# Fixed-expert tiles: weights stationary in the first product, features on partitions, and transposes two tiles ahead

## The edit

For the fixed tiles the first product now has the weights stationary and the transposed input moving, in 8 products of 128 columns (two passes each as before), so that its result has features on partitions: the bias enters as a scalar per partition in ScalarE's Gelu and VectorE's operation (two pieces each), and neither the bias product nor the gated transposes are needed. The 13 other tiles are computed as before. For all tiles the transpose of the gathered input, and its copy, stand two tiles ahead instead of one. The selection matrix of the fixed tiles is no longer built, and some loads share a semaphore.

```diff
-            pool.tensor_scalar(sel[:, 0:E], rte[:, C_TILE:C_TILE + E].unsqueeze(2).to_broadcast([P, E, P]),
-                               rte[:, C_SELROW:C_SELROW + 1], None, ALU.is_equal).then_inc(sel_base, 1)
...
             def gate(i):
...
-                nc.scalar.activation(gel_r[:, i % 2], ps[:, 4 + i % 2, F:2 * F], ACT.Gelu).then_inc(ge_done, 1)
+                if i >= E:
+                    nc.scalar.activation(gel_r[:, i % 2], ps[:, 4 + i % 2, F:2 * F], ACT.Gelu).then_inc(ge_done, 1)
+                    return
+                for j in range(FC):
+                    ins = nc.scalar.activation(gel_r[:, i % 2, j * P:(j + 1) * P],
+                                               ps[:, 4 + i % 2, F + j * P:F + (j + 1) * P], ACT.Gelu,
+                                               bias=mult[:, (E + i) * FC + j:(E + i) * FC + j + 1])
+                ins.then_inc(ge_done, 1)
...
             tile_in(0)
+            tile_in(1)
             for i in range(NT):
                 gate(i)
-                if i + 1 < NT:
-                    tile_in(i + 1)
+                if i + 2 < NT:
+                    tile_in(i + 2)
...
+            def gated_features(i):
+                dve.wait_ge(ge_done, i + 1)
+                if i >= 2:
+                    dve.wait_ge(y2_mm, i - 1)
+                for j in range(FC):
+                    ins = nc.vector.scalar_tensor_tensor(
+                        aT[:, i % 2, j], ps[:, 4 + i % 2, j * P:(j + 1) * P],
+                        mult[:, (2 * E + i) * FC + j:(2 * E + i) * FC + j + 1],
+                        gel_r[:, i % 2, j * P:(j + 1) * P], ALU.add, ALU.mult)
+                ins.then_inc(a_done, 1)
...
             for i in range(NT):
-                if i >= 1:
+                if i > E:
                     gated_in(i - 1)
-                gated(i)
+                if i < E:
+                    gated_features(i)
+                else:
+                    gated(i)
                 if i >= 2:
                     tile_out(i - 2)
...
                 o = ps[:, 4 + i % 2, :]
+                if i < E:
+                    for half_at in (F, 0):
+                        for j in range(FC):
+                            at = half_at + j * P
+                            for c in range(DC):
+                                col = e * WC + c * 2 * F + at
+                                last = mm(o[:, at:at + P], wres[:, col:col + P], xT[:, i % 2, c], c == 0, c == DC - 1)
+                    last.then_inc(f1_mm, 1)
+                    return
                 mm(o, sel[0:BIAS_ROWS, i], bias_t[:, :], True, False)
...
             def second(i, e):
-                pe.wait_ge(at_done, i + 1)
+                if i < E:
+                    pe.wait_ge(a_done, i + 1)
+                else:
+                    pe.wait_ge(at_done, i - E + 1)
...
             tile_transposed(0)
+            tile_transposed(1)
             for i in range(NT):
...
                 first(i, experts_of[i])
-                if i + 1 < NT:
-                    tile_transposed(i + 1)
-                if i >= 1:
+                if i + 2 < NT:
+                    tile_transposed(i + 2)
+                if i > E:
                     gated_transposed(i - 1)
                 if i >= 2:
                     second(i - 2, experts_of[i - 2])
```

More of the change, by code:

```diff
@@ L193, in vit_tower_kernel @@
         stage = stage_mem[:, :].rearrange("p (e n) -> p e n", e=NS)
-        mult = sb("mult", [P, E * FC])
+        mult = sb("mult", [P, E * 3 * FC])
         bias_f = sb("bias_f", [BIAS_ROWS, 2 * F])
@@ L255, in vit_tower_kernel @@
         ld_qkv = [sem(f"ld_qkv{i}") for i in range(3)]
-        ld_mlp, ld_gate, ld_b2 = sem("ld_mlp"), sem("ld_gate"), sem("ld_b2")
+        ld_mlp, ld_b2 = sem("ld_mlp"), sem("ld_b2")
         ld_sh = [sem(f"ld_sh{e}") for e in range(NS)]
         ld_w = [sem(f"ld_w{e}") for e in range(EARLY)]
-        ld_mult, ld_bias, ld_rte = sem("ld_mult"), sem("ld_bias"), sem("ld_rte")
+        ld_rte = sem("ld_rte")
         ld_xg = [sem(f"ld_xg{j}") for j in range(NXG)]
@@ L282, in vit_tower_kernel @@
         y_mm, y_done = sem("y_mm"), sem("y_done")
-        scaled, sel_base, sel_over, bias_done, bias_step = (
-            sem(n) for n in ("scaled", "sel_base", "sel_over", "bias_done", "bias_step"))
+        scaled, sel_over, bias_done, bias_step = (
+            sem(n) for n in ("scaled", "sel_over", "bias_done", "bias_step"))
         xr_mm, xr_out = sem("xr_mm"), sem("xr_out")
@@ L362, in _ @@
             sp.dma_start(f2v[:, :], fc2_v).then_inc(ld_mlp, 16)
-            sp.dma_start(gw[:, :], gate).then_inc(ld_gate, 16)
+            sp.dma_start(gw[:, :], gate).then_inc(ld_mlp, 16)
             sp.dma_start(b2_sb[:, :], b2).then_inc(ld_b2, 16)
@@ L367, in _ @@
                 sp.dma_start(stage[:, e], shared[:, e]).then_inc(ld_sh[e], 16)
-            sp.dma_start(bias_f[:, :], bias1).then_inc(ld_bias, 16)
-            sp.dma_start(mult[:, :], mults).then_inc(ld_mult, 16)
+            sp.dma_start(bias_f[:, :], bias1).then_inc(ld_rte, 16)
+            sp.dma_start(mult[:, :], mults).then_inc(ld_rte, 16)
             sp.dma_start(rte[:, :], rtes).then_inc(ld_rte, 16)
@@ L475, in _ @@
                 times_mult(stage[:, e, W1C:WC], stage[:, e, WC + 2 * FC:WC + 3 * FC])
-            pool.wait_ge(ld_bias, 16)
+            pool.wait_ge(ld_rte, 48)
             pool.tensor_copy(bias_t[:, :], bias_f[:, :]).then_inc(bias_step, 1)
@@ L488, in _ @@
             pool.wait_ge(bias_done, 2)
-            pool.wait_ge(ld_rte, 16)
             pool.tensor_copy(tri_bf[:, :], rte[:, C_TRI:C_TRI + P]).then_inc(tri_done, 1)
-            pool.tensor_scalar(sel[:, 0:E], rte[:, C_TILE:C_TILE + E].unsqueeze(2).to_broadcast([P, E, P]),
-                               rte[:, C_SELROW:C_SELROW + 1], None, ALU.is_equal).then_inc(sel_base, 1)
-            pool.wait_ge(ld_mult, 16)
             for e in range(E):
@@ L937, in select @@
                     nc.vector.match_replace(rep[:, t], top[:, t], lg[:, t], -2.0).then_inc(top_done, 1)
-                dve.wait_ge(ld_rte, 16)
+                dve.wait_ge(ld_rte, 48)
                 dve.wait_ge(top_done, 2 * TT + 1)
@@ L1094, in _ @@
             add_input(1)
+            def gated_features(i):
[8 more added lines that the diff above has]
+                ins.then_inc(a_done, 1)
             def gated(i):
                 dve.wait_ge(ge_done, i + 1)
-                if i >= 2:
-                    dve.wait_ge(at_mm, i - 1)
+                if i >= E + 2:
+                    dve.wait_ge(at_mm, i - E - 1)
                 nc.vector.tensor_tensor(a_r[:, i % 2], ps[:, 4 + i % 2, 0:F], gel_r[:, i % 2],
@@ L1103, in gated_in @@
             def gated_in(i):
-                dve.wait_ge(at_mm, i + 1)
-                if i >= 2:
-                    dve.wait_ge(y2_mm, i - 1)
+                dve.wait_ge(at_mm, i - E + 1)
+                dve.wait_ge(y2_mm, i - 1)
                 nc.vector.tensor_copy(aT[:, i % 2].rearrange("p f s -> p (f s)"),
@@ L1394, in mlp_out @@
                     mm(ps[:, MO_BANK + c, 0:HT], f2v[:, c * P:(c + 1) * P], z2[:, n]).then_inc(mo_mm, 1)
-            pe.wait_ge(ld_mlp, 64)
+            pe.wait_ge(ld_mlp, 80)
             first_low(0)
@@ L1426, in logits @@
                 pe.wait_ge(ln3.aff, NH * DC)
-                pe.wait_ge(ld_gate, 16)
                 for t in range(TT):
@@ L1546, in first @@
                     pe.wait_ge(a_done, i - 1)
-                if i == 0:
+                if i == E:
                     pe.wait_ge(bias_done, 2)
-                    pe.wait_ge(sel_base, 1)
-                if i == E:
                     pe.wait_ge(sel_over, 1)
@@ L1563, in gated_transposed @@
                 pe.wait_ge(a_done, i + 1)
-                if i == 1:
+                if i == E:
                     pe.wait_ge(rs_out, 3)
-                if i >= 2:
-                    pe.wait_ge(at_done, i - 1)
+                if i >= E + 2:
+                    pe.wait_ge(at_done, i - E - 1)
                 for f in range(FC):
@@ L1671 @@
     arrays["experts"] = np.concatenate([np.concatenate(weights(e), axis=1) for e in range(NS, NE)])
-    arrays["mults"] = np.concatenate([columns(mult[e]) for e in range(NS, NE)], axis=1)
+    arrays["mults"] = np.concatenate([columns(v) for v in
+                                      (*mult[NS:], *b1[NS:, F:], *b1[NS:, :F])], axis=1)
     bias1 = np.zeros((BIAS_ROWS, 2 * F), f32)
```

## The program it belongs to

```python
comb = jnp.zeros((T, E), xt.dtype).at[jnp.arange(T)[:, None], topk_idx].add(topk_w)   # E = 15, top 3
h = jnp.einsum('td,efd->etf', xt, fc1_w) + fc1_b[:, None, :]
xh, g = (h[..., :F], h[..., F:])                                                     # F = 256
a = jax.nn.gelu(g, approximate=False) * xh * geglu_mult[:, None, :]
yexp = jnp.einsum('etf,edf->etd', a, fc2_w) + fc2_b[:, None, :]
y = jnp.einsum('etd,te->td', yexp, comb)
...
return (y + ys).reshape(s, b, d)
```

## Where the time went without the edit

| | before |
|---|---|
| time, median of 3 (range) | 267.6 us (267.08 to 267.91) |
| profiled execution: time | 267.6 us |
| profiled execution: span | 265.5 us |
| TensorE busy | 228.4 us, 86% |
| GpSimd busy | 140.9 us, 53% |
| VectorE busy | 114.5 us, 43% |
| ScalarE busy | 85.2 us, 32% |
| granted TensorE clock, mean | 0.94 |
| tile stage, first gather to last scatter's start | 144.4 to 243.9 us |

### Profiler output for the unedited kernel

One profiled execution on the slowest core, in us unless ns is written; L12 is line 12 of the kernel. 1 busy time (PEld: TensorE's weight loads), 2 busy tenths in 40 slices (PEclk: granted clock), 3 DMA queues, 4 the chain that ended last, 5 costly groups with the idle time before them and its releaser, 6 DMA issues.

```text
span 265.5 us, 4234 instructions
## 1 busy us (share of the span) xinstructions
PE 228.4 (86%) x1452; PEld 158.6 (60%) x1452; DVE 114.5 (43%) x299; ACT 85.2 (32%) x193; POOL 140.9 (53%) x161
## 2 busy tenths in 40 slices
PE   8994999888978999999999899999999999992000
PEld 5761776677765776787778456666666666661000
DVE  1071523699834221544696033333333333342066
ACT  1010546467737745247200311112222211130010
POOL 0000036576227999996001868777777777746000
PEclk9996899999999999999999899999999999998555
DMA  6999999920029800002000304445545546634612
GB/s 209 343 222 225 388 365 412 400 78 0 2 75 417 341 0 2 0 2 81 15 9 2 104 15 75 83 74 85 82 79 81 79 79 85 81 44 52 160 62 72
DMA packets 16366, 33.06 MB, mean 124 GB/s; under 512 B 2586, under 2 KB 11531, under 8 KB 16060
## 3 DMA queue, kind: packets, MB, share of 16 engines
q1 hardware_dynamic: 10972, 25.48, 28.4%
q0 software_dynamic: 5376, 7.34, 17.6%
HBM read 26.31 MB, written 6.50 MB: 124 GB/s over the span
## 4 chain that ended last, share of the span: by engine, by line
PE 71%; DMA 12%; DVE 5%; ACT 4%; SPq 3%; issue 3%; ACTq 0%; POOLq 0%
PE ps L312 63%; DMA fac_mem<-vblk 6%; DMA acc_dram<-ln_mem,dest_i 4%; PE ps L1536 2%; PE ps L1320 2%; PE ps L1569 2%; DMA stage<-acc_dram 1%; ACT pair_mem L616 1%; ACT pair_mem L622 1%; DMA patches_sb<-x_dram,gather_i 1%; SPq L351 1%; SPq L350 1%; ACT xn L552 1%; DVE stats L1139 1%; DVE ln_mem L1137 1%
## 5 line engine op out<-in xcount | busy, mean ns | idle before, releaser
L312 PE MATMUL ps<-wres,cT 128*128 (+2 forms) x224 | 81.4, 486 | 0.8 <-DVE cT L1107 0.8
L511 POOL DMA_INDIRECT acc_dram<-ln_mem,dest_i x28 | 44.2, 1578 | 16.3 <-DVE ln_mem L1114 14.9
L312 PEld LDWEIGHTS ps<-wres,cT 128*128 128x128 f32 x224 | 40.3, 190 | 19.8 <-issue 14.5
L502 POOL DMA_INDIRECT patches_sb<-x_dram,gather_i x28 | 27.7, 990 | 28.9 <-DVE dest L1067 20.7
L1107 DVE COPY cT<-ps 128x256 f32<-128x256 f32 x28 | 11.9, 425 | 51.6 <-PE ps L1569 51.6
L700 ACT ACTIVATE h<-ps 128x256 f32<-128x256 f32 x28 | 10.8, 384 | 71.2 <-PE ps L312 68.7
L325 POOL TENSOR_TENSOR wres<-wres,cst_sb 128x148 f32<-128x148 f32 x24 | 9.9, 440 | 39.7 <-DVE wres L787 37.3
L470 POOL TENSOR_SCALAR wres<-wres,mult 128x256 f32<-128x256 f32 x30 | 27.0, 928 | 0.0
L312 PE MATMUL ps<-h,stage 128*128 128x296 f32 x64 | 17.6, 415 | 0.0
L1536 PEld LDWEIGHTS ps<-cst_sb,patches_sb 128*128 128x128 f32 x56 | 7.9, 142 | 14.8 <-issue 14.3
L1114 DVE TENSOR_SCALAR ln_mem<-ps,tab 128x256 f32<-128x256 f32 x28 | 13.6, 484 | 4.6 <-PE ps L312 1.7
(11 more groups left out here) (176 smaller groups left out, 370.8 us busy)
## 6 DMA issues: line engine op xcount, KB each, us to landing
wres<-experts SPq DMA_DIRECT2D x15, 768.0 KB, 15.2
wres<-ut SPq DMA_DIRECT2D x3, 768.0 KB, 11.4
patches_sb<-patches SPq DMA_DIRECT2D x6, 288.0 KB, 4.9
stage<-shared SPq DMA_DIRECT2D x2, 771.0 KB, 17.4
acc_dram<-zrow SPq DMA_DIRECT2D x1, 1536.0 KB, 23.1
stage<-acc_dram SPq DMA_DIRECT2D x2, 512.0 KB, 4.2
tok_w_sb<-tok_w SPq DMA_DIRECT2D x6, 128.0 KB, 3.8
cst_sb<-csts SPq DMA_DIRECT2D x1, 537.0 KB, 6.9
```

The source lines that it names most:

```text
L312: return nc.tensor.matmul(o, w, x, start=start, stop=stop)
L502: pool.indirect_dma_start(out=xg[:, i % NXG], out_offset=None, in_=x_dram[:, :], in_offset=bass.IndirectOffsetOnAxis(ap=gather_i[:, i:i + ...
L511: pool.indirect_dma_start(out=acc_dram[:, :], out_offset=bass.IndirectOffsetOnAxis(ap=dest_i[:, i:i + 1], axis=0), in_=ys[:, i % NYS], in_ ...
```

## Forecast, written ahead of the run

GpSimd and the gathers were to bind before TensorE: the two-tile loop, 0.2 to 0.3 us above 3.24 a tile, adds about 5.5 us, the first scatter comes about 1.6 us earlier, net about +4: 271.5 us, range 267.3 to 275.5.

## Timing with the edit

Run time went up by 5.0%.

| | before | changed |
|---|---|---|
| time, median of 12 runs (range) | 268.74 us (265.68 to 271.46) | 283.13 us (279.34 to 286.48) |
| ratio to before, 95% interval | | 1.0505 (1.045 to 1.056) |
| profiled execution: time / span | 267.6 / 265.5 us | 282.15 / 280.1 us |
| first gather to last scatter's start | 144.44 to 243.90 us, 99.5 | 145.27 to 260.38 us, 115.1 |
| scatter 0 to scatter 21 | 68.0 us, 3.24 a tile | 82.5 us, 3.93 a tile |

What follows compares the result with a forecast made beforehand.

Steps and rivals of the forecast that it cites:

- TensorE's own work falls by about 5 us: Fixed tiles: without bias product and gated transposes, TensorE needs about 2.9 us a tile, 5 us less over 15 tiles.
- GpSimd can't go below 3.17 us a tile, and so TensorE's gain doesn't arrive: Tile stage: a scatter and a gather cost GpSimd 3.17 us a tile; it and the gathers bind before TensorE.
- The loop now spans two tiles and exceeds 3.24 us a tile: Tile stage, scatter to second scatter behind: 6.9 us, 3.46 a tile (last 13: 3.57), about 5.5 us over some 21 scatters.
- About 3.0 us to its landing: Loop term: from a gather's issue to its landing, read off the first gather; steady ones taken as hardly quicker.
- 0.48 us for VectorE: Loop term: VectorE's time between the second product and the 0.28 us to the scatter.
- The first scatter comes 1.6 us earlier: Start of the tile stage: second product 0 is reached sooner, so the first scatter goes about 1.6 us earlier.
- The way to the other side, 264.5 us by gathers that land in 2.6 us: Rival: loop falls under GpSimd's 3.17 us a tile, end 3 us earlier; chance of faster by over 0.3%: 0.15.

## Looking back

### Why the direction was right and the size was not

**Main cause of the measured outcome.** The change puts the transposes of gathered rows two tiles ahead in TensorE's order, while the ring of gather buffers keeps six places and a gather is issued only behind a scatter. That closes a loop of two tiles: scatter i, gather i+6, transpose of tile i+6, second product i+2, scatter i+2. It took 7.9 us on average, 3.93 us a tile, above the 3.24 us at which TensorE ran the tiles before. Shown from three sides: with this part alone the kernel before took 281.5 us, ratio 1.051, as much as with the whole change (283.1 us, ratio 1.051), its tile stage 12.0 of the 15.6 us longer; the change without this part took 266.2 us, ratio 0.995; and the whole change with eight gather buffers took 262.5 us, ratio 0.975.

**TensorE's own work falls by about 5 us (right).** With eight buffers a fixed tile took 2.87 us on TensorE instead of 3.24; 15 tiles make 5.6 us. There TensorE never waited in the steady tiles, so the saving reached the end: that kernel was 5.7 us faster than the kernel before on the same chip (262.5 against 268.3 us). Sixteen narrow pieces of the first product went at 0.11 us each, like the 30 weight loads of the slot table's product before the tile stage (3.42 us), from which the forecast took the figure.

**GpSimd can't go below 3.17 us a tile, and so TensorE's gain doesn't arrive (right on the pace, not in general on the gain).** With the transposes one tile ahead, scatters came 3.19 us apart, GpSimd had only 0.30 us ahead of each transfer, and the kernel gained 0.5% only: the gain of TensorE is lost there, not in the narrow products. With eight buffers GpSimd kept the same 3.19 us, but the gathers in hand let TensorE run ahead, and the gain arrived.

**The loop now spans two tiles and exceeds 3.24 us a tile (right in kind, too small).** The forecast summed a round, from a scatter to the second one behind it: 6.9 us for fixed tiles and 7.1 for the last 13, which makes 5.5 us more over 21 scatters; the 21 scatters took 82.5 us instead of 68.0, which is 14.5 us. Two terms were mis-sized:

- "About 3.0 us to its landing" was taken from the first gather, which had an empty queue. Behind a scatter it was 3.47 us on average (3.34 in the fixed tiles, 3.63 in the others). 0.47 us over 10.5 rounds is 4.9 us. The forecast had noted the scatter's data ahead in the queue and then added nothing for it; that this data is what delays the gather isn't shown, as no run took it away.
- "0.48 us for VectorE" left out what stands ahead of the scaling. The gating of a fixed tile now writes directly the buffer that the second product reads, so it has to wait for that product, and it took 0.61 us ahead of the scaling. Over the 6.5 rounds of fixed tiles that is about 4 us. With the scaling put ahead of the gating on VectorE, the changed kernel took 278.1 us, ratio 1.036 instead of 1.051, which is 3.9 us of 268; its tile stage was 3.4 us shorter.

Both add to 8.9 us, against the 9.0 by which 14.5 exceeds 5.5. By groups: fixed tiles 3.98 us where 3.46 was forecast, the others 3.89 where 3.57 was, and in the others, which have no such gating, the longer landing alone (0.63 us a round) makes up the 0.32.

The Trainium skill, page "DMA: Bandwidth & Descriptors", section "Anatomy of one DMA — SWDGE (gpsimd) path", puts a transfer issued by GpSimd at about 2.0 us fixed plus its bytes at 436 GB/s. For the 128 KB of a gather that is an estimate of 2.3 us. The traces don't agree for these row-wise gathers: in the changed kernel no transpose started less than 2.76 us after its gather's issue, counted from the start of GpSimd's instruction (0.99 us long), and the measurement decides.

**The first scatter comes 1.6 us earlier (wrong).** It came 14.47 us after the first gather, 14.19 before. Second product 0 was reached only 0.3 us sooner (157.32 us, 12.05 behind the first gather; 12.36 before), and from there to the scatter it took 0.6 us more, with the gating ahead of the scaling again. Two things held the product back. The transpose of tile 1 now stands ahead of the first product of tile 0 and waited 1.12 us for its gather, so that this product began 5.06 us after the first gather instead of 4.21. And the first Gelu started at 153.82 us, 1.5 us after the end of that product, and TensorE's third product waited 0.74 us for the gating behind it. Why this Gelu was late isn't settled (below). All this adds 1.9 us to what was forecast. The lines of the changed kernel:

```profile
150.05 0.44 PE L1552 MATMUL ps<-cst_sb,patches_sb 128*128 128x128 f32 x2 [1.12 <-DMA patches_sb<-x_dram,gather_i]
150.33 1.95 PE L312 MATMUL ps<-cT,wres 128*128 128x128 f32 x16
...
153.82 0.63 ACT L700 ACTIVATE h<-ps,mult 128x128 f32<-128x128 f32 x2 [2.91 <-remote]
...
155.24 2.02 PE L312 MATMUL ps<-cT,wres 128*128 128x128 f32 x16 [0.74 <-DVE cT L1105]
...
157.32 1.03 PE L312 MATMUL ps<-wres,cT 128*128 128x256 f32 x4
```

**The way to the other side, 264.5 us by gathers that land in 2.6 us (did not come).** No transpose found its gather landed that soon: the least was 2.76 us. The time it names was reached another way, by a longer ring.

So 271.5 us was forecast from 3.9 us of loss; the loss was about 14. The step that failed is the sum of the loop, in which the landing was too short by about 5 us over the stage and VectorE's gating, about 4 us, was left out; the late start adds about 2 us. The last six scatters took 0.9 us longer, and outside the tile stage 1.1 us came back.

### What to carry to other kernels

Moving a consumer ahead in an in-order engine takes that distance out of the ring of buffers that feeds it: what counts is the number of tiles around the loop (buffers, less the distance of the consumer ahead of the instruction that lets the next load be issued), and the time round the loop divided by it is a floor on the tile time. Before looking further ahead, write that loop down, with the landing time measured behind other transfers on the same queue and with everything that stands ahead of each step in its engine's order; add buffers by as many as the look-ahead grows. A saving on the engine that decides is worth only the distance to the next one, here 0.05 us a tile to GpSimd's 3.19 us, unless prefetched tiles carry it over, as with eight buffers here. Looking further ahead had a small gain of its own: TensorE ran a fixed tile in 2.87 us with the transposes two tiles ahead and eight buffers, in 3.06 with one tile ahead, where the first product began just behind ScalarE's copy (copy to 178.39, product 178.49 us).

### What the runs showed of the hardware

- Equal gathers of 128 KB, issued 1.88 to 1.89 us after the start of a scatter in each case, were followed by their transposes after 2.76 to 4.62 us in the changed kernel, in no simple order, where TensorE had waited for most of them.
- GpSimd left 0.30 us idle ahead of an indirect transfer that had nothing to wait for; with 1.58 and 0.99 us for the two that makes 3.17 us for a tile. Two kernels of this case ran at 3.19 (transposes one tile ahead, and eight buffers); the kernel before ran at 3.24, set by TensorE.
- A float32 weight load shows 0.19 us in the trace, but 16 in a row took 1.86 us (0.116 each) with products of 128 columns between them, and the 16 products took 1.79 us up to the next instruction, where four of 512 columns took 1.72: float32 products of 128 columns cost 4% more per column than those of 512. The Trainium skill, page "TensorE: Matmul & The Clock Gate", section "LDWEIGHTS (loading the stationary operand)", gives a weight load as its columns over 1.2, in ns, 107 for 128: the pace in the row agrees roughly, the 190 ns of the single records don't.
- In the changed kernel the first Gelu of the tile stage began 1.5 us after its input was complete, with a releaser that the profile doesn't know; so it did, 1.5 us late, in the kernel with scaling ahead of gating. With transposes one tile ahead it began at once (0.04 us), and with eight buffers 0.4 us after its product, which itself ran slowly there (16 pieces in 3.15 us, granted clock 0.50 from 152 to 154 us). The cause is open, and no run isolates it.
